# A transformer block on one core: query weight and products by quarters, two late uses moved, and bias products behind a tile of expert 1

## The chip, the core and the metric

One core of one Trainium2 chip runs the whole kernel. The metric is the device time of one execution in microseconds (us). The engines are PE (TensorE, matrix products), DVE (VectorE), ACT (ScalarE), POOL (GpSimd) and SP (SyncE, which here issues all DMAs).

## The reference

The input x is 8 × 64 × 512 in f32, the context 8 × 1601 × 384. Three blocks follow one another, each added to x:

```
x = x + cross_attention(layernorm(x), context)   # 16 heads of 32, softmax over 1601 keys, Wq Wk Wv Wo with biases
x = x + linear_attention(layernorm(x))           # phi(t) = elu(t) + 1; out = phi(q) (phi(k)^T v) / (phi(q) sum phi(k))
logits = x @ Wg.T                                # 8 experts
topw, sel = top_k(logits, 2); topw = softmax(topw)
cw[token, expert] = topw at the two selected experts, 0 elsewhere
x = x + sum over e of cw[:, e] * (x @ We[e].T + be[e])
```

The third block has no layernorm, and every expert sees all 512 tokens. The output is x in f32.

## The kernel before

Every f32 operand of a large product is split into two f16 parts, hi and lo, and a product is three products, hi·hi, lo·hi and hi·lo, summed in PSUM (`split_mm`, whose instructions have line 327). The high part is a copy or a scaled copy on ACT, the low part a subtraction on DVE or POOL. Weights are scaled by `WS` on the way. The 512 tokens are four tiles of 128 (`TT = 4`), the width 512 is four blocks of 128 (`KD = 4`), the context's 384 three (`KC = 3`).

There is no scheduler: each engine has its own program under `@block.sync`, `@block.gpsimd`, `@block.tensor`, `@block.scalar` and `@block.vector`, and the order in it is the order of the work. Between engines there are only semaphores (`wait_ge`, `then_inc`), which count up.

*The head.* SP issues the loads in order (lines 957 to 968): four tiles of x, the constants (among them the identity for transposes), four small biases, the query weight `wq` as one DMA of 1 MB, the key weight, three blocks of the first context, the value weight. DVE normalises x tile by tile, PE transposes it (line 1122), ACT copies the transposed tile to `zt_hi` (line 1273), DVE makes `zt_lo`. ACT makes the high half of the query weight in two instructions (`first_high`, line 948), one before its last copy of a tile and one after; DVE makes the low half (`first_low`, line 952). PE then has 48 query products (line 1127), for each of the four output blocks c over the four input blocks k: hi·hi for all c, and then the other two parts. Behind them PE waits for the low half of the context (`ctx_lo_ok`), whose second and third block POOL makes (`split_lo`, line 1014).

*The first steps.* Keys and values of the first context are projected in steps g = 4 to 7 from the list `FIRST`; the results lie in a ring of four PSUM banks. A use of a bank is counted three times: `ring_full` by PE, `hi_ok` by ACT when the high part is copied out, `ring_free` by DVE when the low part is. SP stacks projected keys into the operand of the score products (`stack_keys`, line 361, 12 DMAs for each head group, six for each of two banks) once `ring_free` has reached the use that made them; the 12 for the next step wait for the third of the four uses of `FIRST[3]`. In step 7 PE computes scores of pair 1, DVE their maxima (`tile_maxima`, line 1380, and `pair_max`, line 1385), between which PE transposes the maxima (`turn_maxima`, line 1097) ahead of its next products. ACT's `pair_high` casts the next context to f16 (line 1248), in step 7 ahead of a copy.

*The batches.* For each of the 8 batches there are eight steps g: scores of a pair of heads (line 1089), maxima, exponentials, values (`pair_values`, line 1112), and projections of the next batch between. The last batch (`final`) has instead products of the next block (`final_job_tensor`). In batch B-2, step 3, SP loads the weight wk2 (1 MB), the expert biases `be` and the gate weight ahead of that step's `stack_keys` (lines 372 to 375).

*The end.* `tail_tensor` runs the linear attention's key-value products (`kv`, line 526), the output products and then the experts. An expert's tile is 12 products of 128 × 512 (`zt_by`), 512 tokens are four tiles. Four tiles of expert 0 are followed by four transposes of the gate weights `cw` (line 623), which ACT copies out as `cwt` (line 679), four bias products `cwt × be` with 8 rows in f32 (line 629), and four tiles of expert 1; then a loop runs experts 2 to 7 in two sets of four PSUM banks. DVE's `gating` makes `cw`, and its sums into `xs` (lines 875, 880 and 885) count `acc_ok`, on which PE waits for a free bank. ACT makes an expert weight's high half (line 685) and DVE its low half (`weight_lo`, line 426), in slots that alternate.

## Time and profile before

| | us |
|---|---|
| three runs | 734.93, 736.92, 737.14 |
| median | 736.92 |
| the profiled execution | 738.43 |
| span of its instructions | 736.2 |
| PE busy in the span | 706.7 (96%) |
| DVE, ACT, POOL busy | 547.6, 478.2, 316.8 |
| mean granted TensorE clock | 0.988 of full |

The profile is of one execution. A busy time is the sum over an engine's instructions; matrix products are pipelined, so the duration of one overlaps that of the next, and the distance of two starts is what one costs. The chain of waits is followed back from the last instruction, at each step to what released it. The granted clock of a stretch is that of PE, 1.00 being 2.4 GHz. Times are counted from the start of the span.

### The profile page before, as it was taken

What the parts mean: (1) busy time and instruction counts of PE and PEld (TensorE: products, weight loads), DVE (VectorE), ACT (ScalarE), POOL (GpSimd) and SP (SyncE); (2) the same over time, 40 slices, a digit from 0 to 9 for tenths busy, and PEclk for the clock granted to TensorE, in tenths of its full rate; (3) what the DMA queues carried; (4) which work ended last, traced back from release to release, by engine and by line L of the source; (5) the groups of instructions that cost most, each with busy time, mean ns of one, the idle gap of its engine ahead of it and who ended that gap; (6) DMA issues with size and microseconds to landing.
All of it is one profiled execution on the core that took longest, in us unless ns stands there. A gap on an engine that the chain in (4) does not pass through costs nothing.

```text
span 736.2 us, 17976 instructions
## 1 busy us (share of the span) xinstructions
PE 706.7 (96%) x7468; PEld 533.4 (72%) x7468; DVE 547.6 (74%) x898; ACT 478.2 (65%) x729; POOL 316.8 (43%) x119
## 2 busy tenths in 40 slices
PE   3998999999999999999999999989998899999998
PEld 2586888888888888888888888878765657544443
DVE  6555878878787888878788877869888887764552
ACT  4536878877887897788789778868857733111220
POOL 2305634755773475367347536733324373100000
PEclk9999999999999999999999999999999999989999
DMA  8532363446236344723643473554443131002201
GB/s 324 160 73 69 78 212 91 114 93 214 70 77 208 86 106 89 222 69 75 179 121 83 91 220 74 131 133 127 126 126 82 49 107 53 24 8 106 101 13 57
DMA packets 40701, 81.70 MB, mean 111 GB/s; under 512 B 21544, under 2 KB 21672, under 8 KB 38832
## 3 DMA queue, kind: packets, MB, share of 16 engines
q1 hardware_dynamic: 40624, 80.61, 39.6%
q8 instruction: 57, 0.93, 0.6%
q14 instruction: 20, 0.16, 0.1%
HBM read 38.33 MB, written 1.05 MB: 53 GB/s over the span
## 4 chain that ended last, share of the span: by engine, by line
PE 86%; DVE 6%; ACT 2%; DMA 2%; POOL 1%; issue 1%; SPq 1%; POOLq 0%; ACTq 0%; DVEq 0%
PE banks L327 68%; PE banks L1112 6%; PE banks L1089 6%; PE banks L1127 2%; DVE probs L1392 2%; DVE tile_mx L1380 1%; DMA kv_mem<-in_wq 1%; PE banks L1097 1%; PE banks L1102 1%; PE banks L543 1%; ACT probs L1257 1%; DVE kv_mem L1373 1%; PE banks L629 1%; PE banks L463 1%; POOL wkv_lo L421 1%
## 5 line engine op out<-in xcount | busy, mean ns | idle before, releaser
L1024 POOL TENSOR_TENSOR pp<-probs,pp 124x1664 f16<-124x1664 f32 x63 | 210.7, 3345 | 269.1 <-ACT pp L1253 269.1
L327 PE MATMUL banks<-wkv_hi,ctx_hi 128*124 128x256 f16 (+1 forms) x624 | 172.5, 276 | 0.0
L327 PE MATMUL banks<-wkv_hi,ctx_lo 128*124 128x256 f16 (+1 forms) x624 | 170.9, 274 | 0.0
L327 PE MATMUL banks<-wkv_lo,ctx_hi 128*124 128x256 f16 (+1 forms) x624 | 170.8, 274 | 0.0
L1380 DVE TENSOR_REDUCE tile_mx<-banks 124x128 f32<-124x1664 f32 x64 | 121.0, 1890 | 47.5 <-PE banks L1089 47.5
L327 PE MATMUL banks<-ctx_hi,wkv_hi 128*128 128x403 f16 x384 | 129.5, 337 | 0.0
L327 PE MATMUL banks<-ctx_lo,wkv_hi 128*128 128x403 f16 x384 | 129.2, 336 | 0.0
L327 PE MATMUL banks<-ctx_hi,wkv_lo 128*128 128x403 f16 x384 | 129.1, 336 | 0.0
L1392 DVE TENSOR_TENSOR probs<-banks,mx_row 124x1664 f32<-124x1664 f32 x63 | 118.3, 1878 | 2.8 <-ACT mx_row L1244 2.2
L1257 ACT ACTIVATE probs<-probs 124x1664 f32<-124x1664 f32 x63 | 100.2, 1591 | 18.4 <-DVE probs L1392 18.2
L1253 ACT CAST pp<-probs 124x1664 f16<-124x1664 f32 x63 | 99.4, 1577 | 0.0
L327 PEld LDWEIGHTS banks<-wkv_hi,ctx_hi 128*124 128x124 f16 (+1 forms) x624 | 84.7, 136 | 4.9 <-DVE o_mem L1418 0.2
L327 PEld LDWEIGHTS banks<-wkv_lo,ctx_hi 128*124 128x124 f16 (+1 forms) x624 | 84.7, 136 | 2.3
L327 PEld LDWEIGHTS banks<-wkv_hi,ctx_lo 128*124 128x124 f16 (+1 forms) x624 | 84.6, 136 | 0.0
L1216 ACT CAST kv_mem<-banks 124x512 f16<-124x512 f32 (+2 forms) x128 | 63.5, 496 | 28.8 <-PE banks L327 28.1
L1373 DVE TENSOR_TENSOR kv_mem<-banks,kv_mem 124x512 f16<-124x512 f32 (+2 forms) x128 | 73.4, 574 | 11.0 <-ACT kv_mem L1216 10.8
L1014 POOL TENSOR_TENSOR ctx_lo<-ctx_raw,ctx_hi 128x1612 f16<-128x1612 f32 x23 | 74.9, 3257 | 3.2 <-ACT ctx_hi L1279 3.2
L1112 PE MATMUL banks<-kv_mem,pp 124*128 124x65 f16 x1638 | 60.8, 194 | 2.5 <-POOL pp L1024 2.5
L1089 PE MATMUL banks<-q,kv_mem 96*128 96x64 f16 x1664 | 59.0, 193 | 2.6 <-DMA kv_mem<-kst 2.1
L1112 PEld LDWEIGHTS banks<-kv_mem,pp 124*128 124x128 f16 x1638 | 58.7, 98 | 3.6 <-issue 2.7
L327 PEld LDWEIGHTS banks<-ctx_hi,wkv_lo 128*128 128x128 f16 x384 | 37.6, 98 | 28.9 <-issue 0.7
L1089 PEld LDWEIGHTS banks<-q,kv_mem 96*128 96x128 f16 x1664 | 53.2, 98 | 3.3 <-issue 2.2
(170 smaller groups left out, 1037.3 us busy)
## 6 DMA issues: line engine op xcount, KB each, us to landing
ctx_raw<-in_ctxt SPq DMA_DIRECT2D x24, 806.0 KB, 6.5
kv_mem<-kst SPq DMA_DIRECT2D x192, 100.8 KB, 2.2
kv_mem<-zt_hi SPq DMA_DIRECT2D x128, 100.8 KB, 2.2
ctx_raw<-in_we SPq DMA_DIRECT2D x8, 1024.0 KB, 4.8
kv_mem<-zt_lo SPq DMA_DIRECT2D x64, 100.8 KB, 2.2
q<-q_all SPq DMA_DIRECT2D x96, 16.0 KB, 1.9
xs<-in_x SPq DMA_DIRECT2D x4, 256.0 KB, 3.9
kv_mem<-in_wq SPq DMA_DIRECT2D x1, 1024.0 KB, 8.5
```

The source lines that it names most:

```text
L327: mm = nc.tensor.matmul(dst, (lh, ll)[a], (rh, rl)[b], start=first and i == 0, stop=last and i == n - 1)
L1014: nc.gpsimd.tensor_tensor(ctx_lo[:, par, k, :], raw[:, k, :], ctx_hi[:, par, k, :], ALU.subtract).then_inc(ctx_lo_ok, 1)
L1024: nc.gpsimd.tensor_tensor(p_lo, pair_of(n), p_hi, ALU.subtract).then_inc(p_lo_ok, 1)
L1089: mm = nc.tensor.matmul(st[:, t * P + 64 * s:t * P + 64 * s + 64], k3[0:96, 4 * (q % 2) + 2 * (g % 2) + s, t * TK:t * TK + P], q3[0:96, b ...
L1112: mm = nc.tensor.matmul(head_of(bank, s), src[0:w, 2 * t + s].rearrange("p a q -> p (a q)"), vx[0:w, t, g, VH * s:VH * s + 2 * HD + 1], st ...
L1127: mm = nc.tensor.matmul(scores[:, c, :], w_mem[:, a, k, c * P:(c + 1) * P], (zt_hi, zt_lo)[b][:, k, :], start=first and i == 0, stop=last ...
L1216: return nc.scalar.copy(v_hi[0:m, t0:t0 + nt, 8 * hf:8 * hf + 8, :], ring[0:m, bank, 0:nt * 256].rearrange("p (t g f) -> p t g f", t=nt, g=8))
L1253: nc.scalar.copy(p_hi, pair_of(n)).then_inc(p_hi_ok, 1)
L1257: nc.scalar.activation(pair_of(n), pair_of(n), ACT.Exp, scale=SCALE / (WS * WS)).then_inc(exp_ok, 1)
L1373: return nc.vector.tensor_tensor(v_lo[0:m, t0:t0 + nt, 8 * hf:8 * hf + 8, :], ring[0:m, bank, 0:nt * 256].rearrange("p (t g f) -> p t g f" ...
L1380: nc.vector.tensor_reduce(tile_mx[0:TK, :], st[0:TK].rearrange("p (t q) -> p q t", t=NT), AX.X, ALU.max).then_inc(tile_mx_ok, 1)
L1392: nc.vector.tensor_tensor(probs2[0:TK, n % 2].rearrange("p (t q) -> p t q", t=NT), st[0:TK].rearrange("p (t q) -> p t q", t=NT), mx_row[0: ...
```

## The change

At the head, the query weight comes by four DMAs, one for each input block, each with its own semaphore; the constants have their own semaphore too, and the four small bias loads stand behind the context's. ACT makes the high part of a block of the weight before each of its copies of tiles 1 to 3, and the last after them. DVE makes all `zt_lo`, then the four low parts. PE runs the hi·hi products block by block of the input, then all of hi·lo, then all of lo·hi. POOL's memset stands behind its two splits.

In the first steps, DVE's last two uses of `FIRST[3]` stand behind the maxima of pair 2, and ACT's `pair_high(1)` behind all its copies of the first steps. In the last batch, half of the second query bank (`queries`, one of two columns) is computed ahead of the values of step 6. `be` is loaded four times, at partitions 0, 32, 64 and 96.

At the end, tiles 2 and 3 of expert 1 follow expert 0 directly, then one transpose of the padded gate weights `cwp` of all four tiles, tile 0, the four bias products in row groups 32t, and tile 1. DVE makes the low half of expert 2's weight ahead of these sums. PE's waits on `acc_ok` follow the new order of the sums.

```diff
-                sp.dma_start(be_sb, be).then_inc(be_in, 16)
+                for t in range(TT):
+                    sp.dma_start(be_sb[32 * t:32 * t + E, :], be).then_inc(be_in, 16)
...
-        def queries(tp, i, bank, between=None):
+        def queries(tp, i, bank, between=None, columns=(0, 1)):
...
-            for c in (2 * i, 2 * i + 1):
+            for c in (2 * i + j for j in columns):
...
-                return queries(0, i, dst, between)
+                return queries(0, i, dst, between, (1,) if i else (0, 1))
...
+            def second_expert(t):
+                zt_by(e_slots[1], t, banks[:, t, :]).then_inc(moe_full, 1)
...
+            pe.wait_ge(lo2_ok, NW + 2)
+            second_expert(2)
+            second_expert(3)
...
+            pe.wait_ge(acc_ok, 1)
+            nc.tensor.transpose(banks[:, ODD, 0:P], cwp.rearrange("p t e -> p (t e)"), ident).then_inc(cwt_full, 1)
+            second_expert(0)
+            pe.wait_ge(be_in, 16 * TT)
+            pe.wait_ge(cwt_ok, 1)
+            pe.wait_ge(acc_ok, TT)
...
-                mm = nc.tensor.transpose(banks[0:E, 1, t * P:(t + 1) * P], lg[:, 15, t, :], ident)
-            mm.then_inc(cwt_full, 1)
-            pe.wait_ge(be_in, 16)
-            pe.wait_ge(lo2_ok, NW + 2)
-            pe.wait_ge(cwt_ok, 1)
-            for t in range(TT):
-                nc.tensor.matmul(banks[:, t, :], cwt[:, t, :], be_sb, start=True, stop=True).then_inc(be_full, 1)
-            for t in range(TT):
-                pe.wait_ge(acc_ok, TT + t + 1)
-                zt_by(e_slots[1], t, banks[:, ODD + t, :]).then_inc(moe_full, 1)
+                e = slice(32 * t, 32 * t + E)
+                nc.tensor.matmul(banks[:, ODD + t, :], cwt[e, :], be_sb[e, :], start=True, stop=True).then_inc(be_full, 1)
+            second_expert(1)
...
-                        pe.wait_ge(acc_ok, j * 8 + (4 * p + t + 1))
+                        pe.wait_ge(acc_ok, j * 8 + (4 * p + (1, 4, 3, 4)[t]))
...
-            nc.scalar.copy(cwt, banks[0:E, 1, :].rearrange("e (t p) -> e t p", t=TT)).then_inc(cwt_ok, 1)
+            nc.scalar.copy(cwt, banks[:, ODD, 0:P]).then_inc(cwt_ok, 1)
...
+            weight_lo(dve, NW + 2, NW + 3)
...
+            def add_second(n, t):
+                dve.wait_ge(moe_full, TT + n + 1)
+                dve.wait_ge(acc_ok, TT if n < 3 else 3 * TT - 1)
+                nc.vector.scalar_tensor_tensor(xs[:, t, :], banks[:, t, :], lg[:, 14, t, 1:2], xs[:, t, :],
+                                               ALU.mult, ALU.add).then_inc(acc_ok, 1)
...
+            for n, t in enumerate((2, 3, 0)):
+                add_second(n, t)
...
-                dve.wait_ge(acc_ok, t + 1)
-                nc.vector.tensor_tensor(xs[:, t, :], banks[:, t, :], xs[:, t, :], ALU.add).then_inc(acc_ok, 1)
+                dve.wait_ge(acc_ok, 2 * TT - 1)
+                nc.vector.tensor_tensor(xs[:, t, :], banks[:, ODD + t, :], xs[:, t, :], ALU.add).then_inc(acc_ok, 1)
+            add_second(3, 1)
...
-                dve.wait_ge(acc_ok, e * TT + (t + 1))
+                dve.wait_ge(acc_ok, e * TT + TT)
...
-            weight_lo(dve, NW + 2, NW + 3)
-            for t in range(TT):
-                add_expert(1, ODD, t)
...
-            cw, cws = lg[:, 15, :, :], lg[:, 14, :, :]
+            cw, cws = cwp[:, :, 0:E], lg[:, 14, :, :]
...
+            step(nc.vector.memset(cwp, 0.0))
...
-            sp.dma_start(cst[:], consts).then_inc(small_in, 16)
+            sp.dma_start(cst[:], consts).then_inc(cst_in, 16)
+            for k in range(KD):
+                sp.dma_start(wq_raw[:, k, :], wq[:, k, :]).then_inc(wq_in[k], 16)
+            sp.dma_start(wk_raw, wk).then_inc(wk_in, 16)
+            for k in range(KC):
+                sp.dma_start(raw[:, k, :], ctxt[0, :, k, :]).then_inc(raw_in[k], 16)
...
-            sp.dma_start(wq_raw, wq).then_inc(wq_in, 16)
-            sp.dma_start(wk_raw, wk).then_inc(wk_in, 16)
-            for k in range(KC):
-                sp.dma_start(raw[:, k, :], ctxt[0, :, k, :]).then_inc(raw_in[k], 16)
...
-            pool.wait_ge(w_lo_ok, 2)
-            nc.gpsimd.memset(k3[:, :, TP:], 0).then_inc(setup_ok, 1)
...
+            pool.wait_ge(w_lo_ok, KD)
+            nc.gpsimd.memset(k3[:, :, TP:], 0).then_inc(setup_ok, 1)
...
-            pe.wait_ge(small_in, 16 * 5)
+            pe.wait_ge(cst_in, 16)
...
-            def q_products(c, parts, first, last):
-                i, todo = 0, [(k, a, b) for a, b in parts for k in range(KD)]
-                for k, a, b in todo:
-                    mm = nc.tensor.matmul(scores[:, c, :], w_mem[:, a, k, c * P:(c + 1) * P], (zt_hi, zt_lo)[b][:, k, :],
-                                          start=first and i == 0, stop=last and i == len(todo) - 1)
-                    i += 1
-                return mm
...
-            pe.wait_ge(w_hi_ok, 2)
...
+            def q_products(k, c, part):
...
+                a, b = P3[part]
+                return nc.tensor.matmul(scores[:, c, :], w_mem[:, a, k, c * P:(c + 1) * P], (zt_hi, zt_lo)[b][:, k, :],
+                                        start=k == part == 0, stop=k == KD - 1 and part == 2)
...
+            for k in range(KD):
+                pe.wait_ge(w_hi_ok, k + 1)
+                for c in range(KD):
+                    q_products(k, c, 0)
+            pe.wait_ge(ring_free, TT)
...
-                q_products(c, P3[:1], True, False)
-            pe.wait_ge(w_lo_ok, 2)
-            pe.wait_ge(ring_free, TT)
+                for k in range(KD):
+                    q_products(k, c, 1)
...
+            pe.wait_ge(w_lo_ok, KD)
...
-                q_products(c, P3[1:], False, True).then_inc(ring_full, 1)
+                for k in range(KD):
+                    mm = q_products(k, c, 2)
+                mm.then_inc(ring_full, 1)
...
-            pe.wait_ge(w_lo_ok, 3)
+            pe.wait_ge(w_lo_ok, KD + 1)
...
+                        if final and job == ("pv", NP - 2):
+                            pe.wait_ge(ring_free, n0 + (n + 1 - RING + 1))
+                            queries(0, 1, ring[:, (n + 1) % RING, :], columns=(0,))
...
+            def query_weight_high(k):
+                first_high(act, wq_in[k], wq_raw[:, k], (w_mem[:, 0, k], w_mem[:, 1, k]))
...
-                if t == TT - 1:
-                    first_high(act, wq_in, wq_raw[:, 0:2], (w_mem[:, 0, 0:2], w_mem[:, 1, 0:2]))
+                if t:
+                    query_weight_high(t - 1)
...
-            first_high(act, wq_in, wq_raw[:, 2:4], (w_mem[:, 0, 2:4], w_mem[:, 1, 2:4]))
+            query_weight_high(KD - 1)
...
-                        pair_high(act, 1)
...
+            pair_high(act, 1)
...
-            dve.wait_ge(small_in, 16 * 5)
+            for t in range(TT):
+                dve.wait_ge(hi_ok, t + 1)
+                zt_low(t, ring[:, t, :]).then_inc(ring_free, 1)
+            for k in range(KD):
+                first_low(dve, wq_raw[:, k], (w_mem[:, 0, k], w_mem[:, 1, k]), k)
+            first_low(dve, wk_raw, (wkv_hi[:, 0], wkv_lo[:, 0]), KD)
+            dve.wait_ge(small_in, 16 * 4)
...
-            for t in range(TT):
-                if t == TT - 1:
-                    first_low(dve, wq_raw[:, 0:2], (w_mem[:, 0, 0:2], w_mem[:, 1, 0:2]), 0)
-                dve.wait_ge(hi_ok, t + 1)
-                zt_low(t, ring[:, t, :]).then_inc(ring_free, 1)
-            first_low(dve, wq_raw[:, 2:4], (w_mem[:, 0, 2:4], w_mem[:, 1, 2:4]), 1)
-            first_low(dve, wk_raw, (wkv_hi[:, 0], wkv_lo[:, 0]), 2)
...
-                    first_low(dve, wv_raw, (wkv_hi[:, 1], wkv_lo[:, 1]), 3)
+                    first_low(dve, wv_raw, (wkv_hi[:, 1], wkv_lo[:, 1]), KD + 1)
...
-                for m, job in enumerate(FIRST[g - 4]):
+                for m, job in enumerate(FIRST[g - 4][:2 if g == 7 else None]):
...
+            def last_first_uses():
...
+                for n, job in zip((PRE - 2, PRE - 1), FIRST[3][2:]):
+                    dve.wait_ge(hi_ok, n + 1)
+                    lo_job(job, n % RING).then_inc(ring_free, 1)
...
+                    else:
+                        last_first_uses()
```

## Rows read from the trace of the kernel before

**Rows 1.** The page's part 4: shares of the chain that ended last, by engine.

```profile
PE 86%; DVE 6%; ACT 2%; DMA 2%; POOL 1%; issue 1%; SPq 1%; POOLq 0%; ACTq 0%; DVEq 0%
```

**Rows 2.** Chain of waits at the head and the end: start us, us, what.

```profile
4.98 8.55 DMA kv_mem<-in_wq
...
16.09 12.83 PE banks L1127 x48
...
48.77 1.99 PE banks L327 x18
...
646.29 5.67 PE banks L327 x36
...
653.15 4.69 PE banks L629 x8
657.84 75.10 PE banks L327 x336
```

**Rows 3.** Timeline of the head: start us, us, engine, line, operation [idle before <-releaser].

```profile
10.82 0.58 ACT L1273 CAST zt_hi<-banks 128x512 f16<-128x512 f32 x1 [0.44 <-PE banks L1122]
...
16.09 5.92 PE L1127 MATMUL banks<-zt_hi,w_mem 128*128 128x512 f16 x16 [4.32 <-ACT w_mem L948]
...
19.41 1.53 ACT L1279 CAST ctx_hi<-ctx_raw 128x1612 f16<-128x1612 f32 x1 [0.45 <-DMA ctx_raw<-in_ctxt]
...
21.03 6.45 POOL L1014 TENSOR_TENSOR ctx_lo<-ctx_raw,ctx_hi 128x1612 f16<-128x1612 f32 x2 [3.24 <-ACT ctx_hi L1279]
```

**Rows 4.** Timeline of the last of the first steps, columns as above.

```profile
56.08 8.34 SPq L361 DMA_DIRECT2D kv_mem<-kst  x12
...
58.85 1.88 DVE L1380 TENSOR_REDUCE tile_mx<-banks 124x128 f32<-124x1664 f32 x1
...
60.78 0.33 PE L1097 MATMUL banks<-cst,tile_mx 124*128 124x124 f32 x1 [2.25 <-DVE tile_mx L1380]
...
68.06 0.92 PE L1089 MATMUL banks<-q,kv_mem 96*128 96x64 f16 x26
```

**Rows 5.** The page's part 6: DMA issues, KB each, us from issue to landing.

```profile
kv_mem<-kst SPq DMA_DIRECT2D x192, 100.8 KB, 2.2
...
ctx_raw<-in_we SPq DMA_DIRECT2D x8, 1024.0 KB, 4.8
```

**Rows 6.** Stretches: us; busy of PE, PEld, DVE, ACT, POOL; clock; DMA share; GB/s.

```profile
61.80:65.10 3.30, 3.30 (x12) 1.60 (x11) 2.39 (x3) 0.77 (x2) 3.02 (x1) 0.50 0.53 123
491.90:495.10 3.20, 3.20 (x16) 2.98 (x15) 1.55 (x1) 0.07 (x1) 1.83 (x1) 0.50 0.03 6
597.60:601.00 3.40, 2.33 (x20) 1.74 (x20) 2.89 (x10) 1.17 (x2) 2.06 (x2) 1.00 0.77 272
655.70:662.40 6.70, 6.70 (x14) 1.93 (x13) 3.71 (x4) 0.00 (x0) 0.00 (x0) 0.50 0.15 23
```

**Rows 7.** Timeline of the step with the bias load.

```profile
482.43 0.38 SPq L374 DMA_DIRECT2D ctx_raw<-in_be  x1
...
490.60 0.92 PE L1089 MATMUL banks<-q,kv_mem 96*128 96x64 f16 x26 [2.15 <-DMA kv_mem<-kst]
```

**Rows 8.** Timeline around the last attention products.

```profile
580.97 1.59 PE L1112 MATMUL banks<-kv_mem,pp 124*128 124x65 f16 x26 [2.46 <-POOL pp L1024]
...
585.97 0.65 ACT L1231 ACTIVATE o_all<-o_mem 64x32 f32<-64x32 f32 x2 [0.48 <-DVE o_mem L1419]
```

**Rows 9.** Timeline: key-value products and the end.

```profile
586.65 1.16 PE L526 MATMUL banks<-ctx_lo,o_all 64*128 64x129 f32 x8
...
617.54 1.71 PE L526 MATMUL banks<-kv_mem,o_all 64*128 64x129 f32 x16
...
650.91 2.73 DVE L875 SCALAR_TENSOR_TENSOR xs<-banks,kv_mem,xs 128x512 f32<-128x512 f32 x4
...
652.92 1.90 ACT L685 ACTIVATE ctx_hi<-ctx_raw 128x2048 f16<-128x2048 f32 x1
...
658.49 2.28 DVE L426 SCALAR_TENSOR_TENSOR ctx_hi<-ctx_raw,ctx_hi 128x2048 f16<-128x2048 f32 x1
```

More of the change, by code:

```diff
@@ L152, in perceiver_kernel @@
         rowb = sb("rowb", [P, 2, D])
-        be_sb = ctx_raw[0:E, 2 * KD * D:2 * KD * D + D]
+        be_sb = ctx_raw[:, 2 * KD * D:2 * KD * D + D]
         behind = 2 * KD * D + D
@@ L160, in perceiver_kernel @@
         gate = late(8 * TT).rearrange("p (i t) -> p i t", i=8)
-        cwt = late(TT * P)[0:E].rearrange("e (t p) -> e t p", t=TT)
+        cwp = late(P).rearrange("p (t e) -> p t e", t=TT)
+        cwt = late(P)
         bqk = sb("bqk", [P, 2, KD])
@@ L181, in perceiver_kernel @@
         x_in = [sem(f"x_in{t}") for t in range(TT)]
-        small_in, wq_in, wk_in, wv_in = (sem(n) for n in ("small_in", "wq_in", "wk_in", "wv_in"))
+        small_in, cst_in, wk_in, wv_in = (sem(n) for n in ("small_in", "cst_in", "wk_in", "wv_in"))
+        wq_in = [sem(f"wq_in{k}") for k in range(KD)]
         ctx_hi_ok, ctx_lo_ok = sem("ctx_hi_ok"), sem("ctx_lo_ok")
@@ L1153, in _ @@
                     if g == 5 and m == 0:
-                        pe.wait_ge(w_lo_ok, 4)
+                        pe.wait_ge(w_lo_ok, KD + 2)
                     pe.wait_ge(ring_free, n - RING + 1)
```

## The prediction

> **What bounds the kernel now.** I began with the shares of the chain of work that ended last: PE holds 86% of it, and DVE, ACT, DMA and POOL together 11% [rows 1]. So almost only what shortens PE's work, fills a gap of PE or keeps its clock up can move the time. The chain in order of time shows where PE is not at its normal work [rows 2]: until 16.09 it waits for the query weight, 48 query products then take 12.83 us, and at the end eight instructions of the bias products take 4.69 us between the expert products. A timeline of each of these places says what the gap waits for [rows 3, 4, 7, 8, 9], and the table by stretches gives the granted clock after each gap [rows 6]. The profiled execution took 738.43 us, 1.51 above the median of the three runs, 736.92; I work out differences in it and take them off the median.
>
> On the clock the rows say this. After a wait of 2.25 us at 60.78 it stood at 0.50 of full, which is 1.2 GHz, for the 3.3 us from 61.8, and after a wait of 2.15 us at 490.60 again for 3.2 us from 491.9 [rows 4, 6, 7]. In a stretch of 3.4 us with 1.07 us of PE idle it stayed at 1.00 [rows 6]. One such short stretch loses half its length, 1.65 us. From 655.7, two and a half microseconds after the bias products began, it was at 0.50 for 6.7 us, and that loses 3.35.
>
> **Head.** Before, one DMA brings the query weight, 8.55 us from 4.98 to 13.53; ACT makes its high half in two instructions, and PE starts at 16.09 and is done at 28.92 [rows 2]. The change puts the four small bias DMAs behind the context, so the weight's first quarter can be issued at 3.1 where the second DMA behind the constants stood, and its last before 5.0. If it lands in time, ACT's last copy of the transposed rows sets the start: the third ended at 10.82 + 0.58 = 11.4 [rows 3], and the fourth, one tile's transposes and copy later, at some 12.6 (estimate). The same 48 products then end at 12.6 + 12.83 = 25.4. But the next products wait for POOL's low half of the context. POOL works from 21.03 to 27.48 on it, released by ACT's cast of the second context block at 19.41, which itself waits for its DMA [rows 3]. The bytes ahead of that DMA are the same as before, so I leave it where it is: the gain is 28.92 − 27.5 = 1.4, not 3.5. In this case PE idles up to 2.1 us at that gate, as long as the two gaps that were followed by the half clock, and with 1.65 lost the head gives −0.25. If the weight comes no earlier than 13.53, ACT's copies of the rows now stand behind quarters of it: three quarters and three copies at 0.58 each make 3.5, PE starts at 17.0 and the head costs 0.9. The first sixteen products took 5.92 us, 0.37 each, against (12.83 − 5.92) / 32 = 0.216 of the rest [rows 2, 3]; I leave that start-up as it is. The small biases are wanted first by the copies out of the query banks, which PE doesn't wait for. The memset on POOL goes behind the two splits and is wanted only by later keys. I take a gain of 1.0, ends −0.9 and 3.5.
>
> **First steps.** DVE's last two uses of the first steps now stand behind the maxima of pair 2, and ACT's cast of the next context behind its copies. Before, PE waited 2.25 us for a maximum that DVE could begin only at 58.85, and then ran at the half clock; the scores of the next pair came at 68.06 [rows 4]. Without both PE would reach them at 68.06 − 2.25 − 1.65 = 64.2. What comes late instead: the 12 key DMAs of this step. SP issued them from 56.08, 8.34 us for all, so 0.695 each [rows 4], when the first of those two uses was done. That use now follows the maximum (1.88 from about 56, so done before PE gets there), PE's transpose at 60.78 − 2.25 = 58.5, a reduction and itself, and is done at about 59.6. The sixth DMA, the last for the first key bank, starts at 59.6 + 5 × 0.695 = 63.1 and lands 2.2 later [rows 5], at 65.3. So PE waits 1.1 us there, and the gain is 68.06 − 65.3 = 2.75. A wait of 1.1 us is nearest to the stretch that kept its clock, so I take 2.75; with a half-clock stretch it is 1.1. No ring bank is missed, since PE takes the two late banks only after the turn.
>
> **Bias loads.** Four loads of the expert biases stand for one ahead of the key DMAs of a step where PE already waits 2.15 us for these keys. One issue takes 0.38 [rows 7], with a gap of 0.05, so the keys start 3 × 0.43 = 1.3 later. Part of it is covered: with this load at 482.43, one more of 0.43 and the pace of the earlier key DMAs, the sixth is issued by 482.43 + 0.43 + 0.43 + 5 × 0.695 = 486.8 and would land at 489.0, but PE was released at 490.60, so something else, I think the 1 MB weight ahead of them on the same queue, holds them. I take −0.3, ends 0 and −1.3.
>
> **Last queries ahead.** PE idles 2.46 us for POOL before the products at 580.97 [rows 8]. Half of the second query bank, 12 products of 256 columns at 1.99 / 18 = 0.11 [rows 2], 1.3 us, goes into it. But what PE does afterwards waits for ACT and DVE, whose normalising ends at 585.97 and later [rows 8], and they don't get faster. I take 0.2, ends 0 and 1.3.
>
> **End.** The fourth tile of expert 0 ends at 646.29 + 5.67 = 651.96 [rows 2]. Expert 2 begins 24 tiles before 732.94. The 28 tiles from 657.84 took 75.10, of which (662.4 − 657.84) / 2 = 2.28 went to the clock, so one takes 2.60 and expert 2 begins at 670.5. Of the 18.5 us between, four tiles make 10.4; the other 8.1 are transposes 0.45, the wait for ACT's copy 0.7, the bias products 4.69 and the lost clock. After: tiles 2 and 3 to 657.2, one transpose of 0.1, tile 0 to 659.9. The copy lies beside that tile. ACT's next weight, 1.90, now comes behind the copy and ends at 659.5, before at 654.8; DVE's low half follows, 2.28, to 661.8, then three sums at 2.73 / 4 = 0.68, to 663.8, and the second bias sum, taken at the same 0.68, which frees the first bank of expert 2, at 665.2 [rows 9]. On PE, 4.69 less the 1.07 that the clock cost of it gives 3.6 for the bias products one after another: tile 1 then ends at 659.9 + 3.6 + 2.6 = 666.1, a gain of 4.4. They now lie in four row groups and four banks. The nearest rows are the key-value products, where 8 in one row group took 1.16 and 16 in two took 1.71 [rows 9], so the second group added half of the first. If the four overlap wholly they take 0.9, PE is ready at 663.4 and waits 1.8 for DVE: gain 5.3. The half clock may come after either: 1.65 off, or 3.35. The gain lies between 4.4 − 3.35 = 1.05 and 5.3. I take 4.0, the middle of 5.3 and 4.4 − 1.65.
>
> The Trainium skill, page "TensorEngine Tiling (Array Packing)", section Tiling Modes, says that different row tiles work in parallel, and its gotcha on PSUM asks for different banks, as here. By it the four products take the time of one, and the end gives 5.3 because DVE then sets it; the 0.55 added by the second row group agrees in part.
>
> **Sum.** 1.0 + 2.75 − 0.3 + 0.2 + 4.0 = 7.65. The profiled execution would go from 738.43 to 730.8, the median from 736.92 to 729.3.
>
> **Rivals.**
> *All of it comes.* Weight and context land early (3.5), the clock holds (2.75), the bias loads are hidden, 0.2, the row groups overlap (5.3): 11.75, or 725.2. For it speaks that a 1 MB expert weight lands in 4.8 us [rows 5], so the 8.55 of the query weight is mostly queueing behind the inputs ahead of it; against it that the context then would have to come sooner too.
> *The clock falls at each gap.* Head −0.25, first steps 1.1, bias loads −0.3, queries 0.2, end between 1.05 and 2.75: 1.8 to 3.5, so 733.4 to 735.1. For it speaks that two of the three gaps told above were followed by 0.50; against it that the new gaps are shorter, 1.1 and at most 2.1 and 1.8.
> *Slower: the head at half clock.* The weight lands as late as before and PE is fed quarter by quarter from 17.0, so that all 48 products run at half clock, twice the 0.216 of the later ones. They end at 17.0 + 48 × 0.432 = 37.7 instead of 28.92, and 8.8 is lost against the 6.65 of the other parts: 739.1. The kernel is slower as soon as the query products end after 35.6. For it: PE enters the head from a long wait. Against: in the rows the clock rose within the products.
> *The gaps move but nothing is gained*: the key DMAs land 2.8 later than I work out, and the ends are set by DVE at 670: 736 to 737.
>
> **Chances.** Forecast (726.8 to 732) 0.53, all of it 0.17, the clock at each gap 0.17, slower 0.06, nothing gained 0.07. A measurement of this kernel tells 0.3% from no change, 2.2 us, so faster means under 734.7: 0.53 + 0.17 + most of the third, 0.84. Within 0.3% is 0.11, slower 0.05. The range leaves out the far tenth at either side: 725.5 to 734.0.
>
> **What would show it.** Head: the first query product at 12 to 14, and a wait of PE for the low half of the context ending near 27.5. First steps: no wait for the maxima of pair 2, and in its place a wait for key DMAs of about 1 us near 64. Step with the bias loads: its 2.15 us wait up to 1.3 longer. End: expert 2 between 665 and 667.5, released by DVE's sums or directly behind tile 1, and the four bias products in under 2 us if the row groups overlap. The prediction is wrong if the clock table shows 0.50 for over 5 us in new places, or if the query products end later than 29.

## The result, and the profile after

The changed kernel takes 733.63 us (median of 20 runs, 729.96 to 736.40) against 736.46 for the one before (20 runs, 731.31 to 739.12). The ratio is 0.9961, with a 95% interval of 0.9947 to 0.9976. That is 2.8 us or 0.4% faster. The time lies in the range of the prediction and its sign is right, but the gain is little more than a third of the 7.65 that were forecast.

The profiled execution of the changed kernel took 732.31 us. From the page of its profile, the span and the chain by engine:

```profile
span 730.2 us, 17972 instructions
...
PE 80%; DVE 8%; SPq 5%; DMA 3%; issue 3%; ACT 2%; POOL 0%; ACTq 0%; DVEq 0%; POOLq 0%
```

PE's share of the chain fell from 86% [rows 1] to 80%, and DVE, SP's queue and the DMAs took it over. The drop is only in part the change: in four kernels below whose first steps and end are those of before the share goes from 83% to 86%.

The two profiled executions differ by 6.1 us, more than twice the difference of the medians. One fact explains most of such spreads here. Each run gives its span and its mean granted clock, and the span times the clock estimates the time that it would have taken at full clock. Over the 20 runs of the changed kernel this is 724.1 on average, with a standard deviation of 0.6, while the rest, what half-clock stretches cost, goes from 3.6 to 10.3. So the scatter of this kernel is almost wholly PE's clock. Below, "full-clock time" and "clock loss" are these two parts, as means over the runs. For the kernel before they are 725.7 and 8.0 over the 75 of its runs in this study that ran beside the experiments, and there the first part scatters too, by 1.4. The split is an estimate. The first sixteen query products take 5.92 us in the kernel before [rows 3] and 5.31 in `e_end` below, where the next sixteen of the changed kernel take 3.62; yet the clock column shows 1.00 for the former and 0.50 for most of the latter. So a difference of about 1 us in either part is not safe.

These are the places that the prediction argued from, in the changed kernel. First comes the chain of waits in order of time (start us, us, what), for the head, the query products of the second attention and the end:

```profile
9.32 10.34 DMA bvr<-in_bvp
...
19.68 1.87 DVE bvs L1489
...
26.35 0.75 DVE q_all L1499
...
27.23 19.24 PE banks L329 x144
...
588.09 4.97 PE banks L329 x12
...
663.77 0.69 DVE xs L899
...
664.51 62.48 PE banks L329 x288
```

In place of the query weight's DMA [rows 2], the chain of the head begins with a DMA of a small bias (`bvr`, 10.34 us in flight behind the context), goes through DVE's scaling of it and DVE's first query copy, and ends in PE's first key product at 27.23. The timeline of the same stretch (start us, us, engine, line, operation, and in brackets the idle time before and what ended it):

```profile
12.53 5.22 PE L1147 MATMUL banks<-zt_hi,w_mem 128*128 128x512 f16 x16 [0.70 <-ACT zt_hi L1303]
...
18.28 6.45 POOL L1033 TENSOR_TENSOR ctx_lo<-ctx_raw,ctx_hi 128x1612 f16<-128x1612 f32 x2 [8.21 <-ACT ctx_hi L1309]
...
19.68 1.87 DVE L1489 TENSOR_SCALAR bvs<-bvr 128x4 f32<-128x4 f32 x1 [2.41 <-DMA bvr<-in_bvp]
...
21.54 4.89 DVE L1492 TENSOR_TENSOR ctx_lo<-ctx_raw,ctx_hi 128x1612 f16<-128x1612 f32 x1
...
27.23 0.33 PE L329 MATMUL banks<-ctx_hi,wkv_hi 128*128 128x403 f16 x1 [2.58 <-DVE q_all L1499]
```

The query products start at 12.53, as forecast, and POOL's low half of the context is ready at 24.73, earlier than I had left it, because the context landed earlier too. But PE then idles 2.58 us for `q_all`. DVE waited for the bias until 19.68, and then POOL was at work: DVE's tiny scaling took 1.87 instead of 0.16, and its low half of the first context block 4.89 instead of 1.83.

The key DMAs of the first steps, and PE's waits for key DMAs there and in the step with the four bias loads:

```profile
58.01 8.37 SPq L363 DMA_DIRECT2D kv_mem<-kst  x12
...
64.26 0.92 PE L1108 MATMUL banks<-q,kv_mem 96*128 96x64 f16 x26 [1.71 <-DMA kv_mem<-kst]
...
487.94 0.92 PE L1108 MATMUL banks<-q,kv_mem 96*128 96x64 f16 x26 [2.83 <-DMA kv_mem<-kst]
```

The wait of 2.25 for a maximum [rows 4] is gone, and one of 1.71 for the keys stands in its place. In the step with the bias loads PE waits 2.83 instead of 2.15 [rows 7].

The last attention products, to be read against [rows 8]: PE's waits, and then the table by stretches (us; busy of PE, PEld, DVE, ACT, POOL; clock; DMA share; GB/s):

```profile
576.64 0.95 PE L1131 MATMUL banks<-kv_mem,pp 124*128 124x65 f16 x26 [0.77 <-POOL pp L1043]
...
584.13 1.94 PE L477 MATMUL banks<-cst,o_all 128*128 128x128 f32 x8 [1.29 <-ACT o_all L1258]
```

```profile
576.70:579.60 2.90, 2.72 (x52) 2.29 (x52) 2.49 (x6) 2.86 (x5) 0.71 (x3) 1.00 0.01 3
579.60:582.60 3.00, 1.67 (x23) 1.44 (x20) 2.68 (x8) 1.81 (x6) 0.00 (x0) 0.97 0.02 5
582.60:585.60 3.00, 1.71 (x9) 1.50 (x8) 0.86 (x6) 1.62 (x4) 0.00 (x0) 0.50 0.32 77
585.60:588.60 3.00, 3.00 (x13) 2.14 (x12) 2.47 (x6) 2.98 (x5) 0.00 (x0) 0.50 0.03 10
588.60:591.60 3.00, 3.00 (x9) 1.03 (x7) 2.08 (x9) 2.04 (x2) 2.46 (x1) 0.50 0.00 0
591.60:594.60 3.00, 3.00 (x13) 1.18 (x11) 1.45 (x3) 0.00 (x0) 1.61 (x1) 0.83 0.34 44
```

The wait for POOL is down from 2.46 to 0.77, as intended. But PE is now only 1.67 of 3.00 and 1.71 of 3.00 busy between 579.6 and 585.6, and the clock stands at 0.50 from 582.6 until past 591.6, about 10 us. Before, it was at 0.50 for some 3.4 us in this part, from 580.6 to about 584. The transposes, key-value products and query products that run in these 10 us are on the path: the 24 query products alone took 7.62 instead of 5.35.

The end, to be read against [rows 2, 9]:

```profile
659.09 1.14 PE L640 MATMUL banks<-ctx_raw,kv_mem 8*128 8x512 f32 x8
...
661.00 2.06 DVE L891 SCALAR_TENSOR_TENSOR xs<-banks,kv_mem,xs 128x512 f32<-128x512 f32 x3
...
664.51 0.60 PE L329 MATMUL banks<-ctx_hi,zt_hi 128*128 128x512 f16 x2 [1.58 <-DVE xs L899]
```

The bias products take 1.14 instead of 4.69 [rows 2], and PE waits 1.58 for DVE's bias sum before expert 2.

### The profile page after: what moved, and what is told of

The parts are those of the page before. It is cut to its first block, busy times and chain, and to the rows that moved or that the text cites. A ratio compares the mean times of both kernels' runs of the same rounds, so it can differ in the third digit from the quotient of the medians.

```text
span 730.2 us, 17972 instructions
## 1 busy us (share of the span) xinstructions
PE 700.3 (96%) x7465; PEld 530.2 (73%) x7465; DVE 551.7 (76%) x901; ACT 477.8 (65%) x731; POOL 316.9 (43%) x119
## 4 chain that ended last, share of the span: by engine, by line
PE 80%; DVE 8%; SPq 5%; DMA 3%; issue 3%; ACT 2%; POOL 0%; ACTq 0%; DVEq 0%; POOLq 0%
PE banks L329 64%; PE banks L1108 6%; PE banks L1131 5%; SPq L363 2%; DMA bvr<-in_bvp 1%; DMA kv_mem<-kst 1%; DVE probs L1422 1%; DVE tile_mx L1410 1%; SPq L352 1%; PE banks L1116 1%; DVE kv_mem L1403 1%; PE banks L546 1%; PE banks L1121 1%; PE banks L529 1%; PE banks L466 1%
## 5 line engine op out<-in xcount | busy, mean ns | idle before, releaser
L1284 ACT ACTIVATE probs<-probs 124x1664 f32<-124x1664 f32 x63 | 100.3, 1591 | 18.9 <-DVE probs L1422 18.7
```

Of the source, the lines that this page charges most:

```text
L1284: nc.scalar.activation(pair_of(n), pair_of(n), ACT.Exp, scale=SCALE / (WS * WS)).then_inc(exp_ok, 1)
```

## The experiments

### Each of the four parts alone

Each kernel is the one before with one part of the change. The core of each edit, with other lines left out:

```diff
# e_head: the query weight by quarters, small biases behind the context, products block by block
+            for k in range(KD):
+                sp.dma_start(wq_raw[:, k, :], wq[:, k, :]).then_inc(wq_in[k], 16)
# e_first: the two late uses and the late cast of the next context
-                for m, job in enumerate(FIRST[g - 4]):
+                for m, job in enumerate(FIRST[g - 4][:2 if g == 7 else None]):
+                        last_first_uses()
# e_end: the end, with the four loads of the expert biases
+            second_expert(2)
+            second_expert(3)
+                nc.tensor.matmul(banks[:, ODD + t, :], cwt[e, :], be_sb[e, :], start=True, stop=True).then_inc(be_full, 1)
# e_q: half of the second query bank ahead of the values of step 6
+                        if final and job == ("pv", NP - 2):
+                            pe.wait_ge(ring_free, n0 + (n + 1 - RING + 1))
+                            queries(0, 1, ring[:, (n + 1) % RING, :], columns=(0,))
```

> Only the head of the change (query weight by quarters, its products by blocks, small biases behind the context). Theory A (a stretch at half clock belongs to a run, not to a place: in the 20 runs of the changed kernel span times mean granted clock is 722.7 to 725.3, so the time varies with the clock alone, and only the time at full clock is changed by an edit): time at full clock 727.4 of before goes down by about 1.5, as the changed kernel's first key product came at 27.23 instead of 28.76; PE still idles some 2.5 for the small biases. Theory B (a stretch belongs to the wait in front of it): the same 1.5, as the head's clock is hardly changed. Both: about 0.998 of before.

> Only the first steps of the change (last two uses behind the maxima of pair 2, the cast of the next context last). Locally PE's wait of 2.25 for the maximum goes and one of about 1.7 for key DMAs comes. Theory A: the time at full clock falls by 2.25 - 1.71 = 0.5, and the mean clock loss of the runs stays, so about 0.999 of before. Theory B: the half-clock stretch of 1.65 behind the old wait goes in most runs, so 2.3 less, 0.997.

> Only the end of the change with its three more bias loads. Theory A: of the 5.3 that the two profiles show between expert 0 and expert 2, 3.35 was a half-clock stretch that comes in other places of other runs, so the time at full clock falls by 2.0, less 0.7 for the bias loads: 1.3, or 0.998 of before. Theory B: the stretch belongs to the bias products, so 5.3 - 0.7 = 4.6 less, 0.994.

> Only the half of the second query bank ahead of the values of step 6 in the last batch. Theory A: the 9.6 us at half clock that the changed kernel's profile shows behind it are of that run, and the edit itself is worth little: within 0.5 of before at full clock, 1.000. Theory B: the edit causes the stretch, and the 3.6 that the changed kernel lost between 569 and 599 come in most runs: 1.005.

Measured, 12 runs of each, and 35 of the kernel before beside them:

| part alone | median us | ratio to before (95%) | full-clock time | clock loss |
|---|---|---|---|---|
| before | 735.78 | 1 | 725.8 | 7.7 |
| head | 735.77 | 1.000 (0.9971 to 1.0028) | 726.4 | 7.7 |
| first steps | 732.94 | 0.9964 (0.9945 to 0.9983) | 724.3 | 6.5 |
| end | 732.25 | 0.9952 (0.9926 to 0.9978) | 723.7 | 5.8 |
| queries ahead | 738.62 | 1.0037 (1.0012 to 1.0062) | 725.5 | 11.1 |

The parts' medians add up to 0 − 2.8 − 3.5 + 2.8 = −3.5, near the −2.8 of the whole. The queries ahead cost 2.8, and all of it is clock: their full-clock time is that of before. The end and the first steps gain from both. The head shows no gain, within 2.1 us either way.

On the clock neither theory holds alone. Theory A is right in that run-to-run scatter is clock, and wrong in that edits leave its mean alone: it moves from 5.8 to 11.1. Theory B is right on the queries, and by the traces on the first steps and the end too (the table in the last section): their stretches at 0.50 come with the old order and are gone with the new one. In `e_q` the clock falls in the same place as in the whole change:

```profile
581.00:584.00 3.00, 1.56 (x31) 1.12 (x29) 2.45 (x6) 2.17 (x5) 0.00 (x0) 1.00 0.03 5
584.00:587.00 3.00, 2.04 (x10) 1.77 (x11) 1.79 (x10) 1.87 (x6) 0.00 (x0) 0.59 0.03 12
587.00:590.00 3.00, 3.00 (x14) 2.67 (x14) 1.26 (x4) 2.37 (x6) 0.00 (x0) 0.50 0.21 75
590.00:593.00 3.00, 3.00 (x10) 1.27 (x9) 3.00 (x11) 2.97 (x2) 1.25 (x1) 0.50 0.00 0
593.00:596.00 3.00, 3.00 (x11) 1.18 (x10) 0.84 (x3) 0.29 (x1) 2.82 (x1) 0.71 0.00 0
```

Busy 1.56 of 3.00 and 2.04 of 3.00 of PE, and then 0.50 until past 593, as in the changed kernel.

The heads of these kernels show why the profile before misled me. `e_first`, `e_end` and `e_q` have the old head. The first key product in the kernel before and then in these three, one kernel after the other:

```profile
28.76 0.33 PE L327 MATMUL banks<-ctx_hi,wkv_hi 128*128 128x403 f16 x1
```

```profile
26.00 0.33 PE L327 MATMUL banks<-ctx_hi,wkv_hi 128*128 128x403 f16 x1
```

```profile
26.16 0.33 PE L328 MATMUL banks<-ctx_hi,wkv_hi 128*128 128x403 f16 x1
```

```profile
26.91 0.33 PE L327 MATMUL banks<-ctx_hi,wkv_hi 128*128 128x403 f16 x1
```

With the old head this product comes at 26.00 to 26.91, and in the three other kernels below that keep this head at 25.99 to 26.37. The profiled execution of before, at 28.76, was late by 1.9 to 2.8, because there the query weight landed at 13.53. `e_head` has the new head:

```profile
9.05 10.78 DMA bvr<-in_bvp
...
27.60 0.33 PE L328 MATMUL banks<-ctx_hi,wkv_hi 128*128 128x403 f16 x1 [2.00 <-DVE q_all L1479]
```

Its first key product comes at 27.60. With 27.23 in the changed kernel and 27.64 in `e_noq` below, the new head is about a microsecond later than the old one without its late weight.

### The whole change without the queries, and the queries computed twice

`e_noq` is the changed kernel without the queries ahead. `e_qdup` is the kernel before with the half bank ahead, and the whole bank computed once more in its old place; the bank is written anew, so PE merely does 12 products more. Against `e_q`:

```diff
             if kind == "q2":
                 pe.wait_ge(lo2_ok, 4)
-                return queries(0, i, dst, between, (1,) if i else (0, 1))
+                return queries(0, i, dst, between)
```

> The whole change without the half of the query bank ahead. Theory A (the edit of the queries costs clock wherever it stands): its own cost of 3.0 alone (738.79 against 735.78, means) goes, so 733.3 - 3.0 = 730.3, and the stretch at half clock after the last attention products is 3.4 us long as before and not 10. Theory B (the clock lost depends on the whole course of the run, and the cost alone does not add up): within 1 of the changed kernel, 732.3 to 734.3.

> The half of the query bank is computed ahead and a second time in its old place, so the work of PE behind the last values is that of before and its wait for POOL is filled too. Theory A (the clock falls for 10 us because the work that was moved leaves gaps of PE behind the last values): 735.8 as before, stretch 3.4 us. Theory B (it falls because of the work in the wait, or by chance): 738.8 as with the queries moved, stretch 10 us.

`e_noq` took 730.71 (12 runs, ratio to before 0.9940, 0.9917 to 0.9963), with a full-clock time of 724.6 and a clock loss of 4.4 against the changed kernel's 7.2. So 2.9 come back when the edit is left out, again as clock, and in its profile the stretch at 0.50 around the last values is 3.4 us long again: theory A, and the parts add up.

`e_qdup` took 736.86 (12 runs, 1.0006, 0.9978 to 1.0034): the cost of the edit is gone although its work still stands ahead and fills the wait. The clock loss is 7.5, against 11.1 of `e_q`. The table by stretches of its profile:

```profile
578.00:581.00 3.00, 3.00 (x48) 2.76 (x47) 2.49 (x6) 2.92 (x5) 0.64 (x3) 1.00 0.01 3
581.00:584.00 3.00, 2.40 (x39) 2.05 (x36) 2.59 (x9) 1.69 (x5) 0.00 (x0) 1.00 0.02 5
584.00:587.00 3.00, 1.63 (x13) 1.50 (x14) 0.88 (x7) 2.24 (x6) 0.00 (x0) 1.00 0.21 79
587.00:591.00 4.00, 3.79 (x14) 1.50 (x13) 4.00 (x13) 3.97 (x4) 1.16 (x1) 0.57 0.02 6
```

The last values start at 581.44 in `e_q` and at 581.29 here. From 581 to 584 PE is 2.40 of 3.00 busy, where `e_q` had 1.56, and 1.63 from 584 to 587; the clock holds until 587, and the stretch at half clock behind it is some 3.4 us long, not 10. So it isn't the work in the wait that costs, but the work that is missing behind the last values. How the dips of PE's busy time set the length of the stretch stays open: here too a dip is followed by 0.50, and `e_end`, which doesn't have this edit, shows some 7 us of it in this place.

### The head, mended

`e_head2` is the head alone, with the small biases behind the query weight and DVE's scaling ahead of the key weight's low half. Against `e_head`:

```diff
             for k in range(KD):
                 sp.dma_start(wq_raw[:, k, :], wq[:, k, :]).then_inc(wq_in[k], 16)
+            sp.dma_start(braw[:, 0, :], bq).then_inc(small_in, 16)
...
+            sp.dma_start(bvr[:], bvp).then_inc(small_in, 16)
             sp.dma_start(wk_raw, wk).then_inc(wk_in, 16)
...
-            sp.dma_start(braw[:, 0, :], bq).then_inc(small_in, 16)
...
-            sp.dma_start(bvr[:], bvp).then_inc(small_in, 16)
             sp.dma_start(wv_raw, wv).then_inc(wv_in, 16)
...
                 first_low(dve, wq_raw[:, k], (w_mem[:, 0, k], w_mem[:, 1, k]), k)
-            first_low(dve, wk_raw, (wkv_hi[:, 0], wkv_lo[:, 0]), KD)
             dve.wait_ge(small_in, 16 * 4)
             nc.vector.tensor_scalar(bvs[:], bvr[:], WS, None, ALU.mult)
             nc.vector.tensor_scalar(bqk[:], braw[:, 0:2, :], WS, None, ALU.mult).then_inc(bias_ok, 1)
+            first_low(dve, wk_raw, (wkv_hi[:, 0], wkv_lo[:, 0]), KD)
```

> Only the head of the change, but the small biases are loaded behind the query weight, ahead of the key weight, and DVE scales them ahead of the key weight's low half. Theory A (the first key product waits through the ring of banks for the first query copies of DVE, and these for the small biases): PE's idle of 2.0 to 2.6 before the first key product goes, this starts at about 25 instead of 27.6, released by POOL, and the median falls by 1.5 to 2.5 to about 733.8. Theory B (PE would wait as long for the context, which moves back by the four loads): the product starts at 27 and 735.8 stays.

Measured 735.75 (12 runs, 0.9998, 0.9970 to 1.0026). Its timeline:

```profile
15.66 0.16 DVE L1468 TENSOR_SCALAR bvs<-bvr 128x4 f32<-128x4 f32 x1
...
17.48 1.83 DVE L1472 TENSOR_TENSOR ctx_lo<-ctx_raw,ctx_hi 128x1612 f16<-128x1612 f32 x1
...
25.72 0.33 PE L328 MATMUL banks<-ctx_hi,wkv_hi 128*128 128x403 f16 x1 [0.31 <-issue]
```

The scaling takes 0.16 again, the low half of the context 1.83, and the first key product comes at 25.72 with no wait for `q_all`. Theory A's mechanism is right: 27.60 became 25.72. But 25.72 is only 0.3 to 1.2 earlier than the old head of the three profiles above. The run times can't show it: the full-clock time is 725.4 against 726.4 of `e_head` and 725.7 of before. The forecast of this run, 1.5 to 2.5 off the median, was too much; it still took the late head of one profile for the usual one.

### A better version

`e_best` is the changed kernel without the queries ahead and with the mended head; the four bias loads come with the weight of expert 0 in the last batch, and the first of DVE's two late uses stands between the two halves of the maximum, where DVE waited for PE. Against the changed kernel:

```diff
             if w == 1:
-                for t in range(TT):
-                    sp.dma_start(be_sb[32 * t:32 * t + E, :], be).then_inc(be_in, 16)
                 sp.dma_start(wg_raw, wg).then_inc(wg_in, 16)
+            if w == 5:
+                for t in range(TT):
+                    sp.dma_start(be_sb[32 * t:32 * t + E, :], be).then_inc(be_in, 16)
...
+                    if i + g == 0:
+                        last_first_use(PRE - 2, FIRST[3][2])
                     if not last:
                         pair_max(dve, i * NP + (g + 2))
...
-                        last_first_uses()
+                        last_first_use(PRE - 1, FIRST[3][3])
```

> The change without the queries ahead, with the biases behind the query weight, the four expert bias loads moved to a later step of the last batch, and the first of the two late uses ahead of the maximum's second half, so that the key DMAs start about 0.9 earlier. By the parts: end -3.9, first steps -2.8 and 0.9 more, head -2, bias loads about 0.5 more: 735.8 - 10 = 725.7. If the clock loss of the runs does not go down with the parts, only what they show at full clock: -2.1 - 1.5 - 2 - 1.4, 728.8.

Measured 727.11 (6 runs, 724.43 to 727.47, ratio to before 0.9886, 0.9851 to 0.9921), below both kernels. The full-clock time is 721.0, the clock loss 3.6. Rows of its timeline:

```profile
25.53 0.33 PE L329 MATMUL banks<-ctx_hi,wkv_hi 128*128 128x403 f16 x1 [1.00 <-issue]
...
55.30 8.14 SPq L363 DMA_DIRECT2D kv_mem<-kst  x12
...
61.34 0.92 PE L1109 MATMUL banks<-q,kv_mem 96*128 96x64 f16 x26 [0.49 <-DMA kv_mem<-kst]
```

The first key product comes at 25.53. The key DMAs of the first steps begin 2.7 earlier than in the changed kernel, 1.7 of which is the head, and PE waits 0.49 for them instead of 1.71. Moving the bias loads is not seen: PE's wait in their old step is 2.13, and over thirteen profiles it goes from 1.66 to 3.17, whether none (1.73 to 3.17), one (1.71 to 2.52) or four of these loads (1.66 to 2.83) stand there.

To see the head's share in the better version, it was run again beside one with the old head.

> The better version (726.65 mean of 6) with the head of before: one DMA for the query weight, its products in the old order. Theory A (the head of before was late in its profiled execution alone, 28.76 against 26.0 to 27.1 for the first key product in the three other profiles with that head): the head is worth about 0.6, so 727.3. Theory B (the head is worth what the profiles of before and of the better version show, 28.76 - 25.53 = 3.2): 729.9.

> The better version once more, beside the one with the old head: 726 to 727.3, time at full clock near 721.

On the same chip the old head gave 729.50 (6 runs, mean 729.03) and the better version 727.96 (6 runs, mean 727.73; 0.9867 of before, 0.9834 to 0.9900). The difference of the means is 1.3, with a standard error of 1.0, and at full clock the two are alike, 722.0 and 721.9, with a standard error of 0.4. The second speaks for theory A, but the run times alone exclude neither its 0.6 nor B's 3.2, so what the mended head is worth stays open. Its start isn't fixed either: the first key product comes at 26.37 with the old head and at 26.68 in the second profile of the better version, where PE idled 2.50 us until POOL's low half of the context was done at 26.58, and the clock then fell to 0.50 for some 3.4 us. That is the wait that the prediction had seen at this gate.

### Bias products in one row group

`e_onerow` is the end alone, with the four bias products in partitions 0 to 7 as before and four transposes for them; their place behind tile 0 is the new one. Against `e_end`:

```diff
-                e = slice(32 * t, 32 * t + E)
-                nc.tensor.matmul(banks[:, ODD + t, :], cwt[e, :], be_sb[e, :], start=True, stop=True).then_inc(be_full, 1)
+                nc.tensor.matmul(banks[:, ODD + t, :], cwt[:, t, :], be_sb[0:E, :], start=True, stop=True).then_inc(be_full, 1)
```

> The end alone, but the four bias products in one row group as before, from four transposes, in their new place behind tile 0. Theory A (different row groups overlap): they take about 3.4 instead of 1.14, PE ends tile 1 about 2.5 later, and expert 2 begins without a wait for DVE, 0.7 to 1.3 later than with four row groups. Theory B (they were slow before by the clock and the wait in front): 1.1 to 1.8, and expert 2 begins at the same distance.

It ran once. The products, and the table by stretches from their start:

```profile
657.51 4.89 PE L640 MATMUL banks<-ctx_raw,kv_mem 8*128 8x512 f32 x8
```

```profile
657.50:662.40 4.90, 4.90 (x10) 1.65 (x10) 4.80 (x5) 0.00 (x0) 0.00 (x0) 0.74 0.31 74
662.40:666.20 3.80, 3.80 (x11) 1.32 (x11) 1.90 (x4) 0.00 (x0) 0.00 (x0) 0.50 0.43 181
```

They take 4.89 instead of 1.14, and the clock falls during them and stays at 0.50 through tile 1. Expert 2 begins at 667.07, 23.4 after the gate products' restart at 643.69; in `e_end` the same distance is 18.9, from 644.58 to 663.50. So by these two profiles 4.5 of the end's gain come from the row groups, the products themselves and the clock behind them. Theory A is right on the overlap, and its 0.7 to 1.3 left out the clock, which falls as it did before the change. Of the 24.2 that the kernel before took, 0.8 are left for the other changes of the end.

## Why the prediction was right or wrong

**Head: forecast 1.0, measured 0, within 2.1 either way.** The run times don't exclude the 1.0, but the mechanism failed. The failed sentence is "The small biases are wanted first by the copies out of the query banks, which PE doesn't wait for." PE does: `ring_free`, for which the key products wait, counts these copies of DVE. The biases landed at 19.68 behind the context, and DVE's work then collided with POOL's. I bounded the head from −0.9 to 3.5 and the measured 0 lies inside, but for another reason than the two I gave. A second mistake lies under it: the 16.09 and 28.92 that I started from were of an execution with a late weight. The sum's base was one profile 1.5 above its median, and I took the excess off the total instead of asking in which row it sat.

**First steps: forecast 2.75, measured 2.8.** The key DMAs take the place of the maximum, as told; the wait is 1.7 instead of 1.1, and no half-clock stretch follows it. That the sizes agree so well is partly luck: the median's interval is 1.3 to 4.0, and in the profiles the way from the first key product to these scores shrank from 39.3 to 37.0, by 2.3.

**Bias loads: forecast −0.3, not seen.** The wait varies by up to 1.5 from profile to profile, and not with the number of loads.

**Last queries ahead: forecast 0.2, measured −2.8.** This is the step that cost the prediction most: the wrong sign, and 3.0 of the 4.8 that are missing. I wrote ends of "0 and 1.3", so I excluded a loss. I had asked what PE does after the gap and found that it waits for ACT and DVE, but not what becomes of its clock when it has 1.3 us less to do there. The sign that the prediction gave against itself, 0.50 for over 5 us in new places, came here: some 10 us from 582, where 3.4 had been. My rivals put a falling clock behind waits that an edit creates or leaves; none put it where work is taken away.

**End: forecast 4.0, measured 3.5.** The mechanism and even the moment are right: 665.2 was 18.9 after 646.29, and 664.51 is 18.9 after 645.60. The row groups overlap almost wholly (1.14 where 0.9 was worked out), PE waits 1.58 for DVE where 1.8 was told, and the profile shows 5.3 less between the experts. The products took 1.14 us here against 4.89 in one row group, part of that at half clock. The Trainium skill, page "TensorEngine Tiling (Array Packing)", section Tiling Modes, has different tiles working in parallel, and this case's trace agrees. The median gets 3.5 and not 5.3: of the 5.3, 3.35 were a half-clock stretch, and with the end alone the mean clock loss fell by only 1.9, from 7.7 to 5.8.

**Sum.** 0 + 2.8 + 0 − 2.8 + 3.5 = 3.5, and the whole gave 2.8. The range held the time; the forecast case did not come, and neither did a rival as told. The nearest was the one in which the clock falls at each gap, at 733.4 to 735.1, but its gaps were not the one that mattered.

## What to carry to other kernels

A profile gives one execution: before a row is made a base, ask what that row is in others, and where each run tells span and mean clock, split every difference into full-clock time and clock loss. Work taken out of a busy stretch can cost more than the wait that it fills, when PE runs in pieces behind it and the clock falls on what is on the path; a price of "nothing" for PE work that is moved needs a look at both ends of the move. When a load is moved back, follow the semaphore of its consumer to the end, including counters that several uses share.

## What the runs showed of the hardware

DVE's subtraction with two inputs in SBUF took 1.83 us alone and 4.89 beside POOL's split, and a scaling of 4 elements for each partition 1.87 instead of 0.16, while copies out of PSUM beside the same split took their usual 0.75. The Trainium skill, page "GPSIMD Engine Reference", section Specifications, says that POOL's SBUF interfaces are shared with VectorE, with contention for DVE instructions with two SBUF inputs among others, and the first of these numbers agrees. By the rows DVE waited there rather than ran slowly: POOL's split is two instructions of 3.24 us from 18.28, the scaling ended at 21.55, as the first of them did (21.52), and the subtraction 1.70 after the second. In `e_head` and `e_noq` the scaling started at other times, took 2.07 and 1.97, and again ended within 0.05 of POOL's first instruction.

The granted clock does not follow the length of the wait alone. A wait of 2.15 us was followed by 0.50 [rows 6, 7], while after one of 2.83 in the same step of the changed kernel no stretch at half clock came. In eight of the other profiles waits of 1.66 to 3.17 in this step came with 0.50, and in three waits of 1.83, 2.12 and 2.13 did not.

In other places the stretches belong to the order of the work. Time at 0.50 in the thirteen profiles, each place in the old order and in the new one:

| place | old order | new order |
|---|---|---|
| behind the wait for a maximum in the first steps | some 3.4 us in 7 of 7 | none in 6 of 6 |
| around the last values, queries in place or moved | some 3.4 us in 9 of 10, 7 in `e_end` | some 10 us in 2 of 2 |
| at the bias products of the end | 3.4 to 10 us in 6 of 6, and 7 in `e_onerow` | none in 6 of 6 |

`e_qdup`, with the half bank computed twice, has 3.4 us around the last values.
